# Two weight loads at the start of a graph network stack: issued by ScalarE in a second queue

## The chip, the cores and the metric

The kernel runs on one Trainium2 chip, on eight of its cores at once. Each core has a matrix engine (TensorE, PE in the rows), VectorE (DVE), ScalarE (ACT), GpSimd (POOL), a sync engine (SP) and 16 DMA engines that move data between the chip's main memory and the on-chip buffer. An engine works through its own list of instructions in order and waits on semaphores where it needs another's result. The metric is the device time in microseconds (us) of the slowest core.

## What is computed

Four graph layers, each behind a layer norm and a ReLU and each added to its input `x` of 128 graphs with 128 nodes of 128 features:

```python
h = jnp.maximum(_layernorm(x, axis=-1), 0.0)
x = x + _L0_gnn_ref(h, adj, ...)   # 8-head graph attention: feat_proj = h @ fc_w + fc_b, softmax(leaky(q + k^T) masked), @ fp_w, sigmoid
h = jnp.maximum(_layernorm(x, axis=-1), 0.0)
x = x + _L1_gnn_ref(h, adj, ...)   # graph attention with one head
h = jnp.maximum(_layernorm(x, axis=-1), 0.0)
x = x + _L2_gnn_ref(h, adj, ...)   # (1 + eps) h + adj @ h, then two dense layers
h = jnp.maximum(_layernorm(x, axis=-1), 0.0)
x = x + _L3_gnn_ref(h, adj, ...)   # five steps of message passing with a GRU cell
return x
```

The first attention layer is rearranged: the weights `fc_w` and `fp_w` of a head are multiplied once into one matrix G of that head, and `fc_w` with the query and key vectors into `wk` and `wq`. These products are the first use of the weights in this case.

## The kernel before

Each core takes 16 graphs, in four groups of four. For every engine an order is written out by hand (the table `ORDER`): a list of steps such as `HT:0,0`, and the engine's block goes through its list and issues each step's instructions with the waits on semaphores that the step needs. Nothing reorders them.

The loads are not in the table. The sync engine issues all of them at the start, in the order of its block: x of group 0 (`load_x(0)`), the pack `first_sb` (the identity, the query and key vectors, biases and constants), a small row of biases, then `fc_w` in two halves into `fc_sb[:, 0]` with a semaphore each (`fc_loaded[0]` and `[1]`), the adjacency of group 0, `fp_w` into `fc_sb[:, 1]` (`fp_loaded`), and the other groups and weights. All use the one queue of the sync engine.

The first steps of the engines, which the prediction speaks of (line numbers as in the profile):

- TensorE: `PH` (L524) is 21 products of zeros. `HT:0,0` (L588) transposes the normed group 0 and waits for `h_normed` and `first_sb`. `PB` (L554 to L557) is four tiny products. `PQ` (L544) multiplies `fc_w` by the query and key vectors and waits for `fc_loaded`. `PG:0`, `PG:1` (L533) multiply `fc_w` by `fp_w`. `KQ:0` (L512 to L514) gives keys and queries. `PO` (L567, L568) is the product of the bias `fcb_rep` with `fp_w`.
- ScalarE: `PX` (L811 to L816), `PF` (L827) and `PK:0` (L820, L822) spread constants out of `first_sb`. `LA:0,0` (L870) norms group 0 from `xw`, with `ln_shift` and `ln_rstd` of GpSimd, and signals `h_normed`. The table of its functions is loaded ahead of `PX`, behind `PX`'s wait for GpSimd's zeros.
- VectorE: `LN:0,0` (L1252, L1255) takes the moments of group 0, then `AL:0` and `AM:0` (L1311, L1306) make masks from the adjacency.
- GpSimd: zeros and constants (L1056 to L1064), then `ln_rstd` and `ln_shift` (L1084 to L1093).

Of the kernel before, what the change touches and what calls it, by code (L numbers as in the profile page):

```python
# [198 lines left out]
def adj_gnn_stack_kernel(nc, x, adj, first_pack, fc_pack, row_pack, spread_pack, weight_pack, gru_pack, out):  # L199
    f32, f16 = mybir.dt.float32, mybir.dt.float16  # L200
    ALU, ACT, AX = mybir.AluOpType, mybir.ActivationFunctionType, mybir.AxisListType
    (tensor_order, placed), (scalar_order, _), (gpsimd_order, _), (vector_order, _) = (
        steps_of(ORDER[engine]) for engine in ("tensor", "scalar", "gpsimd", "vector"))
    orders = {"scalar": scalar_order, "gpsimd": gpsimd_order, "vector": vector_order}

    ctx = ExitStack()
    with ctx:
# [3 lines left out]
        def signal(name, unit=1):  # L211
            return Signal(ctx.enter_context(nc.semaphore(name)), unit)
# [62 lines left out]
        fc_loaded, fp_loaded = [signal(f"fc_loaded{half}", 16) for half in range(2)], signal("fp_loaded", 16)  # L275
# [76 lines left out]
        def four(ap):  # L352

            return ap.rearrange("p (b j) -> p b j", b=GB)
# [39 lines left out]
        with ExitStack() as early:  # L394
            fc_sb = early.enter_context(nc.sbuf_tensor("fc_sb", [128, 2, HEADS, D], f32))
# [78 lines left out]
        with nc.Block() as block:  # L474
            @block.sync
            def _(sp):

                def load_x(g):
                    sp.dma_start(four(xw[:, g, :]), x[g * GB:(g + 1) * GB].rearrange("b n d -> n b d"))\
                        .then_inc(x_loaded[g].sem, 16)  # L480

                def load_adj(g):
                    sp.dma_start(four(adj_in[:, g, :]), adj[g * GB:(g + 1) * GB].rearrange("b n d -> n b d"))\
                        .then_inc(adj_loaded[g].sem, 16)

                load_x(0)
                sp.dma_start(first_sb[:, :], first_pack).then_inc(first_loaded.sem, 16)
                sp.dma_start(row_sb[:, :], row_pack).then_inc(row_loaded.sem, 16)
                for half in range(2):
                    sp.dma_start(fc_sb[:, 0, 4 * half:4 * half + 4], fc_pack[0, 4 * half:4 * half + 4].rearrange("h p d -> p h d"))\  # L490
                        .then_inc(fc_loaded[half].sem, 16)
                load_adj(0)
                sp.dma_start(fc_sb[:, 1], fc_pack[1].rearrange("h p d -> p h d")).then_inc(fp_loaded.sem, 16)
                load_x(1)
                load_adj(1)
                load_x(2)
                sp.dma_start(weight_sb[:, :], weight_pack).then_inc(weights_loaded.sem, 16)
                load_adj(2)
                sp.dma_start(gru_sb[:, :].rearrange("p (l d) -> p l d", d=D), gru_pack.rearrange("l p d -> p l d")).then_inc(gru_loaded.sem, 16)
                load_x(3)  # L500
                load_adj(3)
                sp.dma_start(b2_sb, spread_pack.partition_broadcast(128)).then_inc(spread_loaded.sem, 16)

                sp.wait_ge(*out_stored.at(S))

            @block.tensor
            def _(pe):
# [8 lines left out]
                for st in tensor_order:  # L516
# [57 lines left out]
                    elif kind == "PW":  # L574
                        l = st[1]
                        pe.wait_ge(*gru_loaded.at(0))
                        for free in bank_free(st):
                            pe.wait_ge(*free)
                        mm(bank_of(st)[:, 0:3 * D], gru_sb[:, cols(l)], wihT_sb, start=True, stop=True)\
                            .then_inc(wih_product.sem, 1)  # L580
                    elif kind == "HT":
                        _, n, g = st
                        pe.wait_ge(*first_loaded.at(0))
                        pe.wait_ge(*h_normed[n].at(g))
# [218 lines left out]
            @block.scalar  # L803
            def _(act):
                a = nc.scalar
                for st in scalar_order:
                    kind = st[0]
                    if kind == "PX":
# [20 lines left out]
                    elif kind == "PG":  # L829
                        half = st[1]  # L830
# [24 lines left out]
                    elif kind == "PW":  # L855
                        l = st[1]
                        act.wait_ge(*wih_product.at(l))
                        a.activation(wih_hi[:, l, :], bank_of(st)[:, 0:3 * D], ACT.Copy).then_inc(wih_hi_ready.sem, 1)
                    elif kind == "LA":
                        _, n, g = st  # L860
                        act.wait_ge(*ln_shift[n].at(scalar_normed[n].index(g)))
                        if g >= RHN[n]:
# [35 lines left out]
                    elif kind == "U":  # L898
                        b, half = st[1:]
# [22 lines left out]
                    elif kind == "PT":  # L922
                        b, half = st[1:]
# [127 lines left out]
            def _(pool):  # L1051
                p = nc.gpsimd
                for st in gpsimd_order:
# [18 lines left out]
                    elif kind == "PL":  # L1072
                        src, hi, lo = split_weights[st[1]]
                        pool.wait_ge(*w_hi_ready.at(st[1]))
                        p.tensor_tensor(lo[:, :], src, hi[:, :], ALU.subtract).then_inc(w_lo_ready.sem("gpsimd"), 1)
                    elif kind == "LN":
                        _, n, g = st
                        pool.wait_ge(*ln_moments[n].at(GB * g + GB - 1))
                        if n == 0 and g == 0:
# [484 lines left out]
```

## Time and profile before

| what | us |
|---|---|
| median of three runs | 249.39 |
| the runs | 247.78, 249.39, 251.5 |
| the profiled execution | 248.04 |
| its span on core 7, the slowest | 246.0 |
| spans of the eight cores | 243.9 to 246.0 |
| TensorE busy on core 7 | 233.2 (95%) |

The span is the time from a core's first to its last instruction; the profiled execution took 2.04 us more than the longest of them. A row of the timeline gives the start, the duration, the engine, the line, the operation with its output and input tiles, and in brackets how long the engine had been idle before it and what ended that. SPq and ACTq rows are DMA issues: their duration is that of the issue, not of the transfer. PEclk is the granted clock of TensorE as a share of 2.4 GHz.

### The profile page before, as it was taken

How to read it: one execution, taken by the hardware profiler on the slowest of the kernel's cores; microseconds unless marked ns; L12 is line 12 of the kernel's file. 1: busy time of each engine (PE TensorE's matmuls, PEld its weight loads, DVE VectorE, ACT ScalarE, POOL GpSimd, SP SyncE). 2: the span in 40 equal slices, each digit the busy share in tenths (PEclk: the TensorE clock that was granted, in tenths of full speed). 3: DMA queues.
4: the chain of work that ended last, by engine and by line, in shares of the span. 5: the costliest groups of instructions: out<-in, count | busy, mean ns of one | idle time of the engine just before them, and what ended most of it. 6: DMA issues, size and time to landing. Idle time of an engine off the chain costs nothing.

```text
span 246.0 us, 5689 instructions; the slowest of 8 cores (243.9 to 246.0 us)
## 1 busy us (share of the span) xinstructions
PE 233.2 (95%) x1689; PEld 160.1 (65%) x1689; DVE 215.4 (88%) x734; ACT 202.8 (82%) x546; POOL 128.7 (52%) x149
## 2 busy tenths in 40 slices
PE   7699868999999999999999999999999999999993
PEld 3597346885879697797698575565465555645571
DVE  2366999999999999899997889799979899788995
ACT  4538999999999999999996786988869876966870
POOL 4145499578699888753746557262111502063063
PEclk9859999999999999999999999999999999999999
DMA  4895000000000000000000000000000000000014
GB/s 133 210 235 143 3 0 3 1 1 4 0 4 0 3 3 0 0 3 1 4 0 3 0 1 3 0 3 1 0 3 1 3 0 0 3 0 1 3 43 129
DMA packets 9951, 5.82 MB, mean 24 GB/s; under 512 B 321, under 2 KB 9793, under 8 KB 9922
## 3 DMA queue, kind: packets, MB, share of 16 engines
q1 hardware_dynamic: 7794, 4.42, 7.1%
q10 hardware_dynamic: 2128, 1.05, 1.5%
q8 instruction: 14, 0.23, 0.4%
q14 instruction: 15, 0.12, 0.2%
HBM read 4.42 MB, written 1.05 MB: 22 GB/s over the span
## 4 chain that ended last, share of the span: by engine, by line
PE 82%; DVE 8%; ACT 4%; issue 3%; POOL 1%; DVEq 0%; ACTq 0%; POOLq 0%
PE banks L512 14%; PE banks L514 14%; PE banks L513 14%; PE banks L656 12%; PE banks L645 5%; PE banks L764 3%; PE banks L751 3%; PE banks L524 2%; DVE logit L1328 2%; PE banks L624 2%; PE banks L698 2%; PE banks L533 1%; PE banks L709 1%; PE banks L544 1%; PE banks L588 1%
## 5 line engine op out<-in xcount | busy, mean ns | idle before, releaser
L919 ACT ACTIVATE prob<-prob,negmax 128x128 f32<-128x128 f32 x128 | 49.8, 405 | 0.1
L1134 POOL TENSOR_TENSOR prob<-prob,rowinv 128x512 f32<-128x512 f32 x30 | 34.0, 1152 | 10.2 <-DVE rowinv L1352 10.0
L656 PE MATMUL banks<-u_t,probT 128*128 128x128 f32 x256 | 31.3, 277 | 0.0
L656 PEld LDWEIGHTS banks<-u_t,probT 128*128 128x128 f32 x256 | 30.1, 192 | 1.3 <-DVE probT L1358 0.2
L1328 DVE CUSTOM_DVE_ANT_0 logit<-banks,l_mask_t 128x128 f32<-128x128 f32 x128 | 28.0, 284 | 1.0 <-PE banks L624 1.0
L1182 POOL TENSOR_TENSOR hs_lo<-hs,hs_hi 128x512 f16<-128x512 f32 x10 | 12.5, 1251 | 30.0 <-DVE hs_hi L1506 12.0
L919 ACT ACTIVATION_READ_ACCUMULATOR prob<-prob,negmax 128x1 f32 x128 | 26.1, 204 | 0.0
L512 PE MATMUL banks<-agg_hi_t,wih_hi 128*128 128x512 f16 (+1 forms) x63 | 23.2, 369 | 0.4 <-DVE agg_lo_t L1445 0.4
L512 PE MATMUL banks<-hs_hi,whh_hi 128*128 128x512 f16 (+1 forms) x63 | 23.2, 369 | 0.1
L514 PE MATMUL banks<-hs_hi,whh_lo 128*128 128x512 f16 (+1 forms) x63 | 23.2, 369 | 0.0
L514 PE MATMUL banks<-agg_hi_t,wih_lo 128*128 128x512 f16 (+1 forms) x63 | 23.2, 369 | 0.0
L513 PE MATMUL banks<-hs_lo,whh_hi 128*128 128x512 f16 (+1 forms) x63 | 23.2, 369 | 0.0
L513 PE MATMUL banks<-agg_lo_t,wih_hi 128*128 128x512 f16 (+1 forms) x63 | 23.2, 369 | 0.0
L1173 POOL TENSOR_TENSOR hs<-diff_t,rn_t 128x512 f32<-128x512 f32 (+1 forms) x8 | 9.4, 1184 | 21.2 <-DVE diff_t L1490 21.0
L987 ACT ACTIVATE nat<-banks 128x1024 f16<-128x1024 f16 x16 | 16.0, 1022 | 5.1 <-PE banks L751 4.9
L1252 DVE BATCH_NORM_STATS2 ln_stats_t<-xw 128x6 f32<-128x128 f32 x64 | 13.8, 278 | 5.1 <-DMA xw<-in_x 5.0
L1089 POOL TENSOR_TENSOR ln_rstd_t<-ln_var_t,minus_half 128x4 f32<-128x4 f32 x16 | 17.2, 1074 | 1.3
L645 PE MATMUL banks<-first_sb,prob 128*128 128x128 f32 x128 | 16.5, 273 | 0.5 <-DVE q_rows L1283 0.4
L1032 ACT ACTIVATE rn_t<-rn_t,weight_sb 128x512 f32<-128x512 f32 (+1 forms) x21 | 14.5, 700 | 2.9 <-DVE rn_t L1472 2.7
L1169 POOL TENSOR_TENSOR diff_t<-diff_t,z_t 128x512 f32<-128x512 f32 (+1 forms) x5 | 5.8, 1167 | 20.3 <-DVE diff_t L1478 18.7
L1478 DVE TENSOR_TENSOR diff_t<-hs,rn_t 128x512 f32<-128x512 f32 (+1 forms) x20 | 13.0, 663 | 3.7 <-ACT rn_t L1032 3.5
L645 PEld LDWEIGHTS banks<-first_sb,prob 128*128 128x128 f32 x128 | 14.4, 141 | 2.2 <-POOL prob L1134 0.7
(215 smaller groups left out, 676.2 us busy)
## 6 DMA issues: line engine op xcount, KB each, us to landing
xw<-in_x SPq DMA_DIRECT2D x4, 256.0 KB, 7.0
adj_in<-in_adj SPq DMA_DIRECT2D x4, 256.0 KB, 7.5
out<-xw ACTq DMA_DIRECT2D x3, 256.0 KB, 2.4
weight_sb<-in_weight SPq DMA_DIRECT2D x1, 589.5 KB, 8.0
fc_sb<-in_fc SPq DMA_DIRECT2D x2, 256.0 KB, 6.0
fc_sb<-in_fc SPq DMA_DIRECT2D x1, 512.0 KB, 8.0
gru_sb<-in_gru SPq DMA_DIRECT2D x1, 512.0 KB, 9.8
out<-xw ACTq DMA_DIRECT2D x2, 128.0 KB, 2.3
```

What stands on the lines that cost most here:

```text
L512: mm(dst, a_hi, b_hi, start=start, stop=False)
L513: mm(dst, a_hi, b_lo, start=False, stop=False)
L514: return mm(dst, a_lo, b_hi, start=False, stop=stop)
L645: last = nc.tensor.transpose(bank_of(st, half)[:, cols(h)], prob[:, b % RP, cols(4 * half + h)], ident)
L656: last = mm(bank_of(st)[:, 0:D], probT[:, b % RPT, cols(h)], u_t[:, b % RU, cols(h)], start=(h == 0), stop=(h == HEADS - 1))
L919: a.activation(prob[:, b % RP, cols(h)], prob[:, b % RP, cols(h)], ACT.Exp, scale=sign, bias=negmax[:, b % RP, h:h + 1], accum_out=rowsum[ ...
L987: a.activation(nat[:, s % RN, :], bank_of(st)[:, :].bitcast(f16), ACT.Copy)\
L1032: a.activation(rn_t[:, s % RR, part_of(s)], rn_t[:, s % RR, part_of(s)], ACT.Tanh, bias=bih_sb[:, 2:3])\
L1089: p.tensor_tensor(ln_rstd_t[n][:, g % 2, :], ln_var_t[n][:, g % 2, :], minus_half[:, :], ALU.pow)\
L1134: p.tensor_tensor(four(prob[:, b % RP, c]), four(prob[:, b % RP, c]), rowinv[:, b % RP, 4 * half:4 * half + 4].unsqueeze(2) .broadcast_to( ...
L1252: v.bn_stats(ln_stats_t[n][:, g % 2, b, :], xw[:, g, cols(b)])
L1328: last = v.tensor_tensor_reduce(logit[:, b % RT, cols(h)], two_banks(st)[:, cols(h)], l0_mask[:, g % 2, cols(j)], -1.0, 3e38, ALU.add, ALU ...
```

## The change

The two loads of `fc_w` are taken out of the sync engine's block and put at the head of ScalarE's block. They have the same sources, destinations and semaphores.

```diff
                 sp.dma_start(row_sb[:, :], row_pack).then_inc(row_loaded.sem, 16)
-                for half in range(2):
-                    sp.dma_start(fc_sb[:, 0, 4 * half:4 * half + 4], fc_pack[0, 4 * half:4 * half + 4].rearrange("h p d -> p h d"))\
-                        .then_inc(fc_loaded[half].sem, 16)
                 load_adj(0)
                 sp.dma_start(fc_sb[:, 1], fc_pack[1].rearrange("h p d -> p h d")).then_inc(fp_loaded.sem, 16)
...
             @block.scalar
             def _(act):
                 a = nc.scalar
+                for half in range(2):
+                    act.dma_start(fc_sb[:, 0, 4 * half:4 * half + 4], fc_pack[0, 4 * half:4 * half + 4].rearrange("h p d -> p h d"))\
+                        .then_inc(fc_loaded[half].sem, 16)
                 for st in scalar_order:
```

The sync engine's list behind x of group 0, as a difference (- before, + after; line numbers behind the cut are three lower after the change, so that the load of `fp_w` is L493 before and L490 after):

```order
 L487 DMA first_sb<-in_first 128x150
 L488 DMA row_sb<-in_row 1x514
-L490 DMA fc_sb<-in_fc 128x4x128 x2
 L483 DMA adj_in<-in_adj 128x4x128
-L493 DMA fc_sb<-in_fc 128x8x128
+L490 DMA fc_sb<-in_fc 128x8x128
 L479 DMA xw<-in_x 128x4x128
```

The pair of `fc_sb` halves is gone from between the bias row and the adjacency, and all later loads move up by two places. At the head of ScalarE's list the pair comes in:

```order
-L803 UNCONDITIONAL_BRANCH
+L800 UNCONDITIONAL_BRANCH
+L804 DMA fc_sb<-in_fc 128x4x128 x2
 L811 ACT_TABLE_LOAD
 L811 ACTIVATE fcb_sb_kq<-first_sb 128x64
```

It stands ahead of the load of the function table, with no wait of its own. The lists of TensorE, VectorE and GpSimd keep their order.

## Rows read from the trace of the kernel before

**Rows 1.** The page's list of engines: busy us, share of the span, instructions.

```profile
PE 233.2 (95%) x1689; PEld 160.1 (65%) x1689; DVE 215.4 (88%) x734; ACT 202.8 (82%) x546; POOL 128.7 (52%) x149
```

**Rows 2.** The view of the cores: span and mean granted clock.

```profile
core 6: 243.9 us, clock 0.993
core 7: 246.0 us, clock 0.986
```

**Rows 3.** Timeline of core 7, 0 to 12 us: start, us, engine, line, operation.

```profile
0.73 0.42 SPq L479 DMA_DIRECT2D xw<-in_x  x1
1.20 0.49 SPq L487 DMA_DIRECT2D first_sb<-in_first  x1
...
2.20 0.93 SPq L490 DMA_DIRECT2D fc_sb<-in_fc  x2
...
2.86 1.28 ACT L811 ACT_TABLE_LOAD   x1 [2.86 <-POOL fcb_sb_kq L1061]
...
3.72 0.83 SPq L493 DMA_DIRECT2D fc_sb<-in_fc  x1
...
4.54 0.26 ACT L811 ACTIVATE fcb_sb_kq<-first_sb 128x64 f32<-128x64 f32 x1 [0.39 <-DMA first_sb<-in_first]
...
7.06 0.20 POOL L1093 TENSOR_TENSOR ln_shift_t<-ln_negmean_t,ln_rstd_t 128x4 f32<-128x4 f32 x1
...
7.67 1.64 ACT L870 ACTIVATE hn<-xw,ln_shift_t,ln_rstd_t 128x128 f32<-128x128 f32 x4
...
9.80 0.43 DVE L1311 TENSOR_SCALAR l_mask_t<-adj_in 128x512 bf16<-128x512 f32 x1 [4.36 <-DMA adj_in<-in_adj]
```

**Rows 4.** Timeline of core 7, 7 to 33 us, TensorE.

```profile
9.41 0.63 PE L588 MATMUL banks<-first_sb,hn 128*128 128x128 f32 x4 [1.98 <-issue]
...
10.84 3.40 PE L544 MATMUL banks<-first_sb,fc_sb 128*128 128x2 f32 x16
...
14.10 3.76 PE L533 MATMUL banks<-fc_sb 128*128 128x128 f32 x16
...
17.66 0.50 PE L512 MATMUL banks<-hT_hi,wq_hi 128*128 128x512 f16 x1
...
19.09 2.00 PE L567 MATMUL banks<-fc_sb,fcb_rep 128*128 128x128 f32 x16
```

**Rows 5.** Timeline of core 6, 0 to 20 us, ScalarE and TensorE.

```profile
4.15 0.26 ACT L811 ACTIVATE fcb_sb_kq<-first_sb 128x64 f32<-128x64 f32 x1
...
9.01 0.63 PE L588 MATMUL banks<-first_sb,hn 128*128 128x128 f32 x4 [1.05 <-issue]
...
10.44 2.07 PE L544 MATMUL banks<-first_sb,fc_sb 128*128 128x2 f32 x16
12.37 3.54 PE L533 MATMUL banks<-fc_sb 128*128 128x128 f32 x16
...
17.06 2.00 PE L567 MATMUL banks<-fc_sb,fcb_rep 128*128 128x128 f32 x16
```

**Rows 6.** Stretch of core 7: length, busy us (instructions), PEclk, DMA share, GB/s.

```profile
11.00:17.50 6.50, 6.50 (x32) 6.50 (x33) 4.22 (x22) 1.39 (x4) 1.69 (x5) 0.50 0.96 232
```

**Rows 7.** The same view for a stretch of core 6.

```profile
12.20:15.40 3.20, 3.20 (x16) 3.20 (x17) 2.90 (x18) 1.39 (x4) 1.56 (x4) 0.50 0.98 245
```

**Rows 8.** The same view for two stretches of core 7 in the loads.

```profile
2.00:3.50 1.50, 1.50 (x5) 0.54 (x4) 0.00 (x0) 0.64 (x1) 0.91 (x7) 1.00 0.78 228
...
4.50:9.00 4.50, 2.94 (x14) 1.14 (x12) 0.87 (x7) 4.43 (x10) 1.58 (x4) 1.00 0.80 202
```

**Rows 9.** DMA issues of core 7: count, KB each, median us to landing; then the least, median and longest of the fc loads.

```profile
fc_sb<-in_fc SPq DMA_DIRECT2D x2, 256.0 KB, 6.0
fc_sb<-in_fc SPq DMA_DIRECT2D x1, 512.0 KB, 8.0
...
DMA to landing us min/median/max: 5.6/6.3/8.0
```

**Rows 10.** Timeline of core 7, 226 to 246 us, a DMA issue of ScalarE.

```profile
235.25 0.42 ACTq L1046 DMA_DIRECT2D out<-xw  x1
```

## The prediction

> **What bounds the kernel now.** I read the page first: PE is busy 95% of the span [rows 1], so a gain or a loss has to reach PE's row of work. Next comes the view of the cores [rows 2]: the eight spans lie between 243.9 us (core 6) and 246.0 us (core 7), and the slowest of them is the time. The work is the same on all cores, so I asked where those 2.1 us arise, and the timelines of the two cores answer it in their first 20 us. The first product that uses G's bias input, L567 (step `PO`), starts at 19.09 on core 7 and at 17.06 on core 6 [rows 4, 5]: 2.03 us apart, nearly the whole difference of the spans. From that place on both cores need the same time: 246.0 - 19.09 = 226.91 and 243.9 - 17.06 = 226.84 us. So **the start of L567 plus 226.9 us is the span**, and whatever the change does to the start of L567 arrives at the end unshortened. That is the reading on which everything below rests.
>
> What sets L567? PE works through its list in order. Behind the warm-up it stands idle until L588 (`HT:0,0`), at 9.41 on core 7 with 1.98 us of idle time ahead of it [rows 4]. The profile puts no name on that wait; in the code it is for `h_normed`, and ScalarE's row L870 that makes it ends at 7.67 + 1.64 = 9.31 [rows 3]. ScalarE in turn has no gap from 4.54 on, where it began with `first_sb` as soon as that had landed ("0.39 <-DMA first_sb"), and the other input of L870, GpSimd's `ln_shift`, was there at 7.06 + 0.20 = 7.26, so 0.41 us before it was needed. **The path is: `first_sb` lands, 4.87 us later (4.54 to 9.41) PE starts L588, then L544 at 10.84, L533 at 14.10, L512 at 17.66, L567 at 19.09.** On core 6 the same path starts at 4.15, where the load of the function table ends (2.86 + 1.28 = 4.14), and L588 starts at 9.01 [rows 5].
>
> The weights that the change moves, `fc_sb[:, 0]`, are not on this path. Their two loads are issued from 2.20 on and land 6.0 us later in the median, the longest 6.3 us, so before 9.5 [rows 3, 9]; their first reader L544 starts at 10.84, right behind PE's small products, with no idle time ahead of it [rows 4]. The third fc load lands 8.0 us after its issue at 3.72, so at 11.7, and its reader L533 starts at 14.10.
>
> The last thing to see is the clock. After its idle time TensorE's granted clock falls to 0.50 (1.2 of 2.4 GHz): on core 7 it is 0.50 from 11.0 to 17.5 [rows 6], on core 6 for the shorter stretch 12.2 to 15.4 [rows 7]. L544 takes 3.40 us at the low level on core 7 and 2.07 on core 6, which had the full clock for it. This makes 1.33 of the 2.03 us; 0.40 is the later start of L588, and the rest lies in L533 and the turn from one to the next.
>
> **The change part by part.** *Removed from SP:* two issues, 0.93 us together [rows 3]. Everything behind them in SP's list is issued 0.93 us sooner: adjacency 0, the third fc load, x 1 and so on. Who waits for these? VectorE for adjacency 0 at 9.80, after 4.36 us of idle time [rows 3], but what it makes there are masks, which only steps behind L567 in PE's list need. The bytes in front of adjacency 0 are also the same as before (x 0, `first_sb`, `fc` are all ahead of it or beside it). I cost it at nothing; the cover is VectorE's idle time, and without it there would at most be 0.93 us to win.
>
> *Added to ScalarE:* two issues ahead of its first instruction. One issue of this engine took 0.42 us [rows 10], two took SP 0.93 us. ScalarE leaves the starting barrier with SP, whose first issue is at 0.73, so they end at about 1.7, and the table load waits for GpSimd until 2.86 [rows 3]. Some 1.2 us of that cover remain: cost nothing, 0.9 us if ScalarE had been busy.
>
> *Moved: the data.* This is the part with a price. Before, x 0 (256 KB) and `first_sb` (75 KB), 339 kB in all, were alone at the head of the one queue: from 2.00 to 3.50 the engines moved 228 GB/s x 1.5 us = 342 kB, just those bytes [rows 8]. fc's rows came behind. Now fc's 524 kB start at the same time in a second queue. No row of this trace shows loads from two queues at once, so I bound it. Below, nothing of fc gets in front and `first_sb` lands as before, 0 (a gain is the second rival). Above, all of fc goes ahead: 524 kB / 228 = **2.3 us**. With equal shares 339 kB of fc lie between: 339 / 228 = 1.5 us, and less, since the 228 contain the start of the stream. I take **1.2 us**, the middle of the two ends. x 0 is delayed as well, by about 262 / 228 = 1.15 us with equal shares, but has the 0.41 us of slack, so `first_sb` still comes last.
>
> Of the rules on this: the Trainium skill, DMA: Bandwidth & Descriptors, section "Issuing engines are not separate DMA queues", says that DMAs of different engines run on the same 16 DMA engines and interleave, and that issuing from several engines only saves the sequencer's issue time; its section "Queues, rings and completion order" lets each DMA engine take turns between the queues. By that the second queue adds no bandwidth and `first_sb` gives up half; the sum would be the 1.5 us of equal shares, and this trace cannot show it.
>
> *What follows on PE:* ScalarE's 4.87 us are unbroken, so L588 goes from 9.41 to 10.6 on core 7 and PE's idle time from 1.98 to 3.2 us. *The clock:* on the slow core L544 and L533 already run at 0.50 throughout, so they cannot get dearer. Two things can still move. If the clock comes back at 17.5 as now, 1.2 us later work has more of L533 behind that point: about 1.2 us of it then take half, -0.6. If it stays low further, L512 to L567 (17.66 to 19.09, 1.4 us) take twice as long, +1.4, and L567's own 2.00 us another 2.0. No row shows a longer low stretch than 6.5 us. I take **+0.3 us**, nearer to the lower end, since on both cores the clock came back while, or right after, L533's dense products ran.
>
> **Sum:** +1.2 + 0.3 = +1.5 us on the slowest core. The profiled execution took 248.04 us, 2.04 more than its span; it becomes 249.5. The three runs have their median at 249.39, 1.35 above the profiled one, and lie between 247.78 and 251.5; on the median the forecast is 249.39 + 1.5 = **250.9 us**.
>
> **The rivals.** *One: nothing happens.* ScalarE's rows come so late, or take so little, that `first_sb` lands as before. For it: x 0 and `first_sb` were through by 3.5, early, and the moved weights have over 1 us of slack on PE. Against it: both queues start with the same barrier, and the DMA share from 4.5 to 9 is 0.80, so the engines have little to spare. It gives 249.4, and it is also the case in which the change does nothing that counts.
>
> *Two: faster.* `first_sb` landed at 4.5 on core 7, 1 us after the bytes ahead of it had been moved. If SP's shorter list lets its last part land sooner, the chain starts at 4.15, the end of the table load, as on core 6. L588 is then at 9.02, and with a shorter idle time the clock falls later, as on core 6: L567 at 17.06, -2.0 us, 247.4 on the median. It decides at one point: `first_sb` is there by 4.15 on all eight cores. For it: core 6 was that fast before. Against it: the new queue competes in exactly those microseconds.
>
> *Three: slower than forecast.* The longer idle time keeps the clock at 0.50 through L512 to L567 and into the products behind: +1.2 + 1.4 + some of the 2.0, in all +2.6 to +4, with 3.4 taken 252.8. It decides where the clock has not come back by the end of L533. For it: idle time of 2 us instead of 1 doubled the low stretch from core 6 to core 7. Against it: dense products stand there.
>
> **How the numbers follow.** Forecast (250.0 to 251.9): 0.50. Nothing happens (249.4): 0.18. Three (252.0 to 253.4): 0.20. Two (247.4): 0.12. The range leaves out rival two and the far end of rival three, and is 248.2 to 253.0. What a measurement of this kernel can tell from no change is about 2%, 5 us: below 244.4 or above 254.4. Faster 0.02, from rival two with the fastest run; slower 0.04, from the upper bound of 2.3 us with rival three's clock; within 2% 0.94.
>
> **What would show it.** On the slowest core ScalarE's first row on `first_sb` at about 5.7 instead of 4.54, with a wait on the DMA of some 1.6 us ahead of it on every core; L588 at 10.6, PE's idle time 3.2; `fc_sb` in a ScalarE queue issued at 0.73; L544 with no wait ahead of it; L567 at about 20.6; the span 226.9 us more than that. Were ScalarE's start unchanged, the term of 1.2 us is wrong; were it late and L567 not, the clock paid it back. VectorE's wait for adjacency 0 may shrink without any effect on the end.

## The result, and the profile after

The changed kernel takes 252.97 us (median of 4 runs, 252.56 to 253.82) against 249.10 of the kernel before (median of 4, 247.78 to 251.5). The ratio is 1.0168, 95% interval [1.0117, 1.0219]: slower by 1.7%, 3.9 us on the medians. The ratio and its interval are of fast runs alone, which is why it lies a little above the 1.0155 of the medians. The forecast was +1.5 us; the direction was right, the size was not.

The profiled execution after the change is the slowest of its four and that of before, at 248.04, lies near the fast end, so the two are 5.8 us apart. What follows takes those 5.8 us apart; the step on the medians is about two thirds of them.

The page of the profiled execution (253.82 us, core 0 the slowest: busy us and share of the engines, then the chain that ended last, by line):

```profile
PE 235.0 (93%) x1689; PEld 161.7 (64%) x1689; DVE 215.3 (85%) x734; ACT 202.2 (80%) x546; POOL 128.6 (51%) x149
...
PE banks L509 14%; PE banks L511 14%; PE banks L510 14%; PE banks L653 12%; PE banks L642 5%; PE banks L761 3%; DMA first_sb<-in_first 3%; PE banks L748 3%; PE banks L621 2%; PE banks L695 2%; PE banks L530 1%; PE banks L706 1%; PE banks L541 1%; PE banks L585 1%; ACT hn L870 1%
```

PE is as busy as before within 1.8 us [rows 1], and a transfer has come into the chain: 3% of the span is "DMA first_sb". Three of the cores (span, mean granted clock):

```profile
core 0: 251.8 us, clock 0.969
core 1: 248.7 us, clock 0.975
core 2: 246.8 us, clock 0.983
```

All eight are slower than the 243.9 to 246.0 of before [rows 2], but by very different amounts: core 2 is the fastest, core 0 the slowest. The timeline of core 0 (start, us, engine, line, operation, in brackets the idle time ahead and what ended it; PE's lines are three lower than before, so L585 is L588, L541 L544, L530 L533, L509 L512 and L564 L567):

```profile
0.73 1.06 ACTq L804 DMA_DIRECT2D fc_sb<-in_fc  x2
...
5.73 0.87 DVE L1252 BATCH_NORM_STATS2 ln_stats_t<-xw 128x6 f32<-128x128 f32 x4 [5.73 <-DMA xw<-in_x]
...
8.61 0.26 ACT L811 ACTIVATE fcb_sb_kq<-first_sb 128x64 f32<-128x64 f32 x1 [4.47 <-DMA first_sb<-in_first]
...
13.47 1.09 PE L585 MATMUL banks<-first_sb,hn 128*128 128x128 f32 x4 [6.12 <-issue]
...
16.07 3.58 PE L541 MATMUL banks<-first_sb,fc_sb 128*128 128x2 f32 x16
...
19.50 3.76 PE L530 MATMUL banks<-fc_sb 128*128 128x128 f32 x16
...
23.06 0.63 PE L509 MATMUL banks<-hT_hi,wq_hi 128*128 128x512 f16 x1
...
25.10 2.00 PE L564 MATMUL banks<-fc_sb,fcb_rep 128*128 128x128 f32 x16
```

ScalarE waited 4.47 us for `first_sb` and began at 8.61, where core 7 before began at 4.54 [rows 3]: 4.07 us later. L585 follows 4.86 us behind it, as before (4.87), so also 4.06 us later, at 13.47. L564 starts at 25.10, 6.01 us later than the 19.09 of [rows 4]. So 4.06 us came from the data, and 1.95 us more arose between L585 and L564; from there on the core was 0.2 us shorter than core 7 before. The view of the DMA issues of core 0 (count, KB each, median us from issue to landing) names the transfer:

```profile
fc_sb<-in_fc ACTq DMA_DIRECT2D x2, 256.0 KB, 7.8
...
first_sb<-in_first SPq DMA_DIRECT2D x1, 75.0 KB, 7.4
```

`first_sb`, 75 KB, took 7.4 us; before it was issued at 1.20 and read at 4.54, so 3.3. The same two rows of core 1, the neighbour of core 0 (I take the cores in pairs, 0/1, 2/3, 4/5, 6/7; why is seen below):

```profile
4.66 0.87 DVE L1252 BATCH_NORM_STATS2 ln_stats_t<-xw 128x6 f32<-128x128 f32 x4 [4.66 <-DMA xw<-in_x]
...
5.86 0.26 ACT L811 ACTIVATE fcb_sb_kq<-first_sb 128x64 f32<-128x64 f32 x1 [1.72 <-DMA first_sb<-in_first]
```

Here x of group 0 is 1.07 us earlier than on core 0 and `first_sb` 2.75. In this execution one core of each pair is late: x of group 0 is read at 5.73, 6.37, 6.45 and 6.75 on cores 0, 3, 4 and 7, and at 4.31 to 4.66 on cores 1, 2, 5 and 6 (before 3.54 to 4.12 on all). Which core of a pair is late seems to change between executions: in the third run core 0 had a span of 245.3 us and core 1 of 250.6.

Stretches of core 0 (length, busy us of PE, PEld, DVE, ACT, POOL, then PEclk, DMA share, GB/s):

```profile
0.00:8.59 8.59, 6.04 (x21) 2.31 (x21) 1.25 (x8) 1.28 (x1) 3.75 (x17) 1.00 0.60 146
2.00:2.50 0.50, 0.50 (x2) 0.15 (x1) 0.00 (x0) 0.00 (x0) 0.50 (x3) 1.00 0.10 23
10.00:12.00 2.00, 0.00 (x0) 0.00 (x0) 1.53 (x4) 1.96 (x4) 0.00 (x0) 0.72 0.91 235
12.00:18.00 6.00, 4.53 (x21) 4.53 (x22) 1.60 (x9) 1.37 (x4) 1.56 (x4) 0.50 0.87 206
18.00:24.00 6.00, 6.00 (x27) 5.39 (x28) 2.71 (x13) 2.04 (x6) 1.15 (x3) 0.50 0.66 180
24.00:26.00 2.00, 2.00 (x22) 1.73 (x21) 0.86 (x2) 0.61 (x2) 1.39 (x3) 0.87 0.00 0
```

The same view for core 1:

```profile
2.00:2.50 0.50, 0.50 (x2) 0.15 (x1) 0.00 (x0) 0.00 (x0) 0.50 (x3) 1.00 0.62 184
```

for core 6, up to the landing of its `first_sb`:

```profile
0.00:5.58 5.58, 4.28 (x11) 1.53 (x12) 1.02 (x6) 1.28 (x1) 2.38 (x14) 1.00 0.59 142
```

and for core 7 of the kernel before, up to the same event:

```profile
0.00:4.53 4.53, 3.23 (x9) 1.19 (x10) 0.41 (x3) 1.28 (x1) 2.38 (x14) 1.00 0.38 106
```

Two things are to be seen. First, between 2.0 and 2.5 us the DMA engines of core 0 are at 0.10, those of core 1 at 0.62: the stream of the late core begins about half a microsecond later (0.10, 0.05, 0.13 and 0.12 on the four late cores, 0.53 to 0.62 on the others). That is less than the 1.1 to 2.3 us by which x of group 0 comes later than on the other core of the pair. Second, the bytes that had moved when `first_sb` landed: before, 4.53 us x 106 GB/s = 480 kB; now 5.58 x 142 = 792 kB on core 6 and 8.59 x 146 = 1,254 kB on core 0. That is 312 and 774 kB more, where equal shares of the two queues would add 339 kB and the whole of fc 524 kB.

The clock on core 0 is 0.72 from 10 to 12 us, and 0.50 from 12 to 24, that is from before L585 until behind L530; before, it was 0.50 from 11.0 to 17.5 [rows 6], and L588 and the four tiny products of `PB` still had the full clock. From L585 to L541 now takes 2.60 us (1.43 before), from L541 to L530 3.43 (3.26), from L530 to the first L509 3.56 (3.56), from there to L564 2.04 (1.43): +1.17 +0.17 +0.00 +0.61 = +1.95 us.

### The profile page after: what moved, and what is told of

The parts are those of the page before. It is cut to its first block, busy times and chain, and to the rows that moved or that the text cites. A ratio compares the mean times of both kernels' runs of the same rounds, so it can differ in the third digit from the quotient of the medians.

```text
span 251.8 us, 5689 instructions; the slowest of 8 cores (246.8 to 251.8 us)
## 1 busy us (share of the span) xinstructions
PE 235.0 (93%) x1689; PEld 161.7 (64%) x1689; DVE 215.3 (85%) x734; ACT 202.2 (80%) x546; POOL 128.6 (51%) x149
## 3 DMA queue, kind: packets, MB, share of 16 engines
q1 hardware_dynamic: 6738, 3.89, 6.1%
HBM read 4.42 MB, written 1.05 MB: 22 GB/s over the span
## 4 chain that ended last, share of the span: by engine, by line
PE 77%; ACT 8%; DVE 6%; issue 4%; DMA 3%; POOL 0%; DVEq 0%; SPq 0%; ACTq 0%
PE banks L509 14%; PE banks L511 14%; PE banks L510 14%; PE banks L653 12%; PE banks L642 5%; PE banks L761 3%; DMA first_sb<-in_first 3%; PE banks L748 3%; PE banks L621 2%; PE banks L695 2%; PE banks L530 1%; PE banks L706 1%; PE banks L541 1%; PE banks L585 1%; ACT hn L870 1%
## 5 line engine op out<-in xcount | busy, mean ns | idle before, releaser
L919 ACT ACTIVATION_READ_ACCUMULATOR prob<-prob,negmax 128x1 f32 x128 | 25.2, 197 | 0.0
L509 PE MATMUL banks<-agg_hi_t,wih_hi 128*128 128x512 f16 (+1 forms) x63 | 23.2, 369 | 0.4 <-DVE agg_lo_t L1445 0.4
L509 PE MATMUL banks<-hs_hi,whh_hi 128*128 128x512 f16 (+1 forms) x63 | 23.2, 369 | 0.1
L511 PE MATMUL banks<-agg_hi_t,wih_lo 128*128 128x512 f16 (+1 forms) x63 | 23.2, 369 | 0.0
L511 PE MATMUL banks<-hs_hi,whh_lo 128*128 128x512 f16 (+1 forms) x63 | 23.2, 369 | 0.0
```

The costliest lines, as they stand in the source:

```text
L509: mm(dst, a_hi, b_hi, start=start, stop=False)
L511: return mm(dst, a_lo, b_hi, start=False, stop=stop)
L919: a.activation(prob[:, b % RP, cols(h)], prob[:, b % RP, cols(h)], ACT.Exp, scale=sign, bias=negmax[:, b % RP, h:h + 1], accum_out=rowsum[ ...
```

## The experiments

Ratios are against runs of the kernel before on the same chip. The start of L567 and of ScalarE's first row on `first_sb` is read on every core.

### Is it the bytes, the second queue, or the moment it starts?

**Half the bytes.** Only half 0 on ScalarE, half 1 where it was before (difference against the kernel before):

```diff
-                for half in range(2):
+                for half in range(1, 2):
                     sp.dma_start(fc_sb[:, 0, 4 * half:4 * half + 4], ...
...
             def _(act):
                 a = nc.scalar
+                for half in range(1):
+                    act.dma_start(fc_sb[:, 0, 4 * half:4 * half + 4], ...
```

> Only the first half of the weights is issued by ScalarE, the second stays in the sync engine's queue. Theory S (fc's rows take the DMA engines' time that x of group 0 and first_sb had alone; the delay goes with the bytes beside them): half the bytes, about half the delay, first_sb seen by ScalarE on the slowest core at about 6.3 instead of 8.6 (before 4.5), about 251 us. Theory Q (a second queue hurts by itself, whatever it carries): first_sb at 8 or later on the slowest core and about 253 us, as with both halves.

Measured: 251.92 us, ratio 1.0123 [1.0080, 1.0166]. Cores 0 and 1, the first readers of x of group 0 and of `first_sb`:

```profile
4.31 0.87 DVE L1255 BATCH_NORM_STATS2 ln_stats_t<-xw 128x6 f32<-128x128 f32 x4 [4.31 <-DMA xw<-in_x]
...
5.65 0.26 ACT L814 ACTIVATE fcb_sb_kq<-first_sb 128x64 f32<-128x64 f32 x1 [1.51 <-DMA first_sb<-in_first]
```

```profile
6.54 0.87 DVE L1255 BATCH_NORM_STATS2 ln_stats_t<-xw 128x6 f32<-128x128 f32 x4 [6.54 <-DMA xw<-in_x]
...
7.23 0.26 ACT L814 ACTIVATE fcb_sb_kq<-first_sb 128x64 f32<-128x64 f32 x1 [3.08 <-DMA first_sb<-in_first]
```

`first_sb` is read at 5.04 to 6.15 on the even cores and at 6.58 to 7.33 on the odd ones; x of group 0 at 4.10 to 4.43 and at 6.12 to 6.58. The latest `first_sb`, 7.33, lies between the 6.3 of the one theory and the 8 of the other. With half the bytes about three quarters of the loss remain. The delay isn't proportional to what the second queue carries, and the pattern of the pairs is as strong as with all of it.

**All bytes, no second queue.** Both halves at the head of SP's list, ahead of x of group 0:

```diff
+                for half in range(2):
+                    sp.dma_start(fc_sb[:, 0, 4 * half:4 * half + 4], ...
                 load_x(0)
                 sp.dma_start(first_sb[:, :], first_pack).then_inc(first_loaded.sem, 16)
```

> One queue, both halves ahead of x of group 0 and first_sb in the sync engine's list: all 524 kB are in front. By bytes alone first_sb moves by about 524/228 = 2.3 us plus 0.9 us of issues, at most 3, to 6.8 to 7.5 on all cores, with little spread between the cores, and the time is 252 to 253 us. If the spread of the changed kernel (5.4 to 8.6) comes from two queues competing, this kernel has its cores within 1 us of each other; if it comes from the cores competing for the memory, the spread is here too.

Measured: 254.95 us, ratio 1.0251 [1.0199, 1.0303]. Core 0:

```profile
0.73 0.97 SPq L487 DMA_DIRECT2D fc_sb<-in_fc  x2
...
2.29 0.51 SPq L490 DMA_DIRECT2D first_sb<-in_first  x1
...
7.32 0.87 DVE L1252 BATCH_NORM_STATS2 ln_stats_t<-xw 128x6 f32<-128x128 f32 x4 [7.32 <-DMA xw<-in_x]
7.57 0.26 ACT L811 ACTIVATE fcb_sb_kq<-first_sb 128x64 f32<-128x64 f32 x1 [3.42 <-DMA first_sb<-in_first]
```

On the eight cores `first_sb` is read at 7.46 to 9.36, 3.3 to 5.2 us later than the 4.15 of before; 6.8 to 7.5 was expected. Of this, 1.09 us is its own later issue (2.29 instead of 1.20), which the change doesn't have. The other 2.2 to 4.1 us are what 524 kB ahead of it cost; I had priced them at 2.3 us and called that the upper bound. No core begins its stream as late as the late cores of the change: the DMA share from 2.0 to 2.5 is 0.33 to 0.72 on all. But the cores are not alike here either. The eight lie 1.9 us apart (3.2 in the change), and the two cores of a pair 0.2 to 1.9 us, so a part of the spread is there without a second queue. The late cores of the change lose about as much as if the weights had been put first.

**Second queue, next to no bytes.** Of the kernel before, only the 2 KB row of biases is moved to ScalarE:

```diff
-                sp.dma_start(row_sb[:, :], row_pack).then_inc(row_loaded.sem, 16)
...
             def _(act):
                 a = nc.scalar
+                act.dma_start(row_sb[:, :], row_pack).then_inc(row_loaded.sem, 16)
```

> The kernel before with only the 2 KB row of biases issued by ScalarE at the very start; the second queue exists and begins in the first microsecond, but carries next to nothing. Theory (the loss needs the bytes of the second queue in the first microsecond): first_sb and x of group 0 land as before, 4.1 to 4.6 and 3.5 to 4.2, and the time is within 0.5 us of the kernel before. Rival (a second queue that begins together with the first is enough): one core of each pair begins its stream half a microsecond late, first_sb is at 5 or more there, and the time rises by 1 to 3 us.

Measured: 248.48 us, ratio 1.0005 [0.9984, 1.0025]. Core 0, one of the two latest in this execution, the issue and the first reader of `first_sb`:

```profile
0.73 0.53 ACTq L805 DMA_DIRECT2D row_sb<-in_row  x1
...
4.87 0.26 ACT L811 ACTIVATE fcb_sb_kq<-first_sb 128x64 f32<-128x64 f32 x1 [0.73 <-DMA first_sb<-in_first]
```

`first_sb` is read at 4.15 to 4.94 on the eight cores. The later end of that is 0.3 us beyond what I had expected (x of group 0, at 3.43 to 4.60, 0.4), but no core loses a microsecond, and the time is the same. A second queue that carries only 2 KB costs nothing that can be measured here.

**75 KB in the second queue.** Only `first_sb` itself is moved to ScalarE's head:

```diff
-                sp.dma_start(first_sb[:, :], first_pack).then_inc(first_loaded.sem, 16)
...
             def _(act):
                 a = nc.scalar
+                act.dma_start(first_sb[:, :], first_pack).then_inc(first_loaded.sem, 16)
```

> Only first_sb (75 KB) is issued by ScalarE at the start, all else as in the kernel before. Theory S (bytes beside each other): first_sb is there before the table load ends, so ScalarE starts at 4.15 on all cores; x of group 0 is later by its 75 KB, 0.3 us, which the 0.4 us of slack take; 248 to 249 us. Theory Q (two queues that begin at the same moment make one core of a pair begin 0.5 us late and land its x about 2 us late, whatever they carry): x of group 0 at 5.5 or later on four cores, one of each pair, and 250.5 to 252 us.

Measured: 248.72 us, ratio 1.0041 [1.0017, 1.0065]. Core 7, the latest:

```profile
0.73 0.44 ACTq L805 DMA_DIRECT2D first_sb<-in_first  x1
...
5.44 0.26 ACT L811 ACTIVATE fcb_sb_kq<-first_sb 128x64 f32<-128x64 f32 x1 [1.30 <-DMA first_sb<-in_first]
...
5.77 0.87 DVE L1252 BATCH_NORM_STATS2 ln_stats_t<-xw 128x6 f32<-128x128 f32 x4 [5.77 <-DMA xw<-in_x]
```

Here `first_sb` and x of group 0 start side by side. `first_sb` is read at 4.15 to 5.44, where 4.15 on all cores was expected, and x at 3.89 to 5.77, on one core later than 5.5 and not on one of each pair. A small loss, no gain: taken together, the two loads that the path waits for don't come sooner in two queues.

**The same queue and bytes, 1.04 us later.** ScalarE waits for one of GpSimd's first constants ahead of its issues:

```diff
             def _(act):
                 a = nc.scalar
+                act.wait_ge(*zeroed.at(1))
                 for half in range(2):
                     act.dma_start(fc_sb[:, 0, 4 * half:4 * half + 4], ...
```

> The changed kernel with ScalarE's two issues behind GpSimd's second zeros, at about 1.75, when the sync engine has issued x of group 0 and first_sb. Theory Q: the stream begins at 2.0 on all cores, no core of a pair lags, first_sb lands at 4.5 to 5.2 and the weights in time for their product, 249 to 250 us. Theory S: fc's rows begin 1 us later than in the changed kernel, when two thirds of x are through, so x lands at 4.0 to 4.8, first_sb at 4.8 to 5.6 on all cores, 250 to 251 us. If the weights are late instead, TensorE waits for them ahead of their first product, as with the issue at 2.8.

Measured: 248.75 us, ratio 1.0038 [1.0006, 1.0069]. Core 0, and its first stretch of data:

```profile
1.77 0.98 ACTq L805 DMA_DIRECT2D fc_sb<-in_fc  x2
...
4.36 0.87 DVE L1253 BATCH_NORM_STATS2 ln_stats_t<-xw 128x6 f32<-128x128 f32 x4 [4.36 <-DMA xw<-in_x]
...
4.52 0.26 ACT L812 ACTIVATE fcb_sb_kq<-first_sb 128x64 f32<-128x64 f32 x1 [0.38 <-DMA first_sb<-in_first]
```

```profile
2.00:2.50 0.50, 0.50 (x2) 0.15 (x1) 0.00 (x0) 0.00 (x0) 0.50 (x3) 1.00 0.85 242
```

This is the run that decides. (The profiled execution, 250.91 us, is the slowest of its ten.) The issues stand at 1.77 instead of 0.73, behind those of x of group 0 and `first_sb` (the latter ends at 1.69), nothing else differs, and 1.3 of the 1.7% are gone. x of group 0 is read at 3.54 to 4.42 on all cores, `first_sb` at 4.34 to 4.94 on six of them (5.41 and 6.04 on cores 1 and 5). What cost the time was that fc's rows start together with, or ahead of, the two loads that the path waits for. Whether the moment or the order of issue is what counts, this run doesn't tell apart.

**Later still.** The same, 2.08 us later than in the change; ScalarE's function table is loaded ahead by a copy of zeros, so that the issues don't delay it:

```diff
+                act.wait_ge(*zeroed.at(0))
+                a.activation(warm_sb[:, :], zeros[:, 0:1], ACT.Copy)
+                act.wait_ge(*zeroed.at(5))
                 for half in range(2):
                     act.dma_start(fc_sb[:, 0, 4 * half:4 * half + 4], ...
```

> Both halves stay in ScalarE's queue but are issued behind GpSimd's zeros, at about 2.8 instead of 0.7 (the table load is drawn forward to 0.7 by a one-column copy, so that the issues stand in idle time). Theory S: the rows of x and first_sb have gone by then, first_sb lands at 3.7 to 4.5 on all cores as in the kernel before, TensorE's first transpose starts at 8.7 to 9.4, and the time is that of before, 248 to 249.5 us. Theory Q: first_sb lands late and the time stays near 253 us. If the two extra issues cost ScalarE time, first_sb is seen in time but the transpose starts about 1 us later, 250 us.

Measured: 252.39 us, ratio 1.0148 [1.0095, 1.0201]. Core 3, where L542 is the L544 of before; then its DMA issue:

```profile
2.81 1.05 ACTq L808 DMA_DIRECT2D fc_sb<-in_fc  x2
...
13.26 1.84 PE L542 MATMUL banks<-first_sb,fc_sb 128*128 128x2 f32 x8 [2.88 <-DMA fc_sb<-in_fc]
...
17.17 1.87 PE L542 MATMUL banks<-first_sb,fc_sb 128*128 128x2 f32 x8 [2.07 <-DMA fc_sb<-in_fc]
```

```profile
fc_sb<-in_fc ACTq DMA_DIRECT2D x2, 256.0 KB, 12.1
```

`first_sb` is read as early as before (3.90 to 4.61 on the eight cores) and L586, the transpose, starts at 8.77 to 9.47, as before. The loss has only changed its place: in SP's queue adjacency 0, `fp_w` and x of group 1 are by now beside fc, whose halves take 12.1 us to land (8.7 at the least of the eight cores), and L542 waits 2.88 and 2.07 us for them. In the change itself they land in 5.0 to 7.8 and nobody waits for them. So the weights have little slack: they lose it if they come behind, and the path loses it if they come ahead.

### Is the clock a term of its own?

**The change with 14 more warm-up products**, so that PE's idle time ahead of L585 is nearly filled:

```diff
-WARM_UP = (12,5,4,4)
+WARM_UP = (12,5,18,4)
```

> The changed kernel with 14 more products of zeros in the third warm-up step, some 3 us, which fill TensorE's idle time ahead of its first transpose. Theory C (of the 6 us that the slowest core lost up to the bias product, 2 are the clock, which falls in the idle time): the clock stays at 1.0 longer, the way from the first transpose to the bias product shrinks from 9.6 to 11.6 us to about 8 to 9, and the time falls by 1 to 2.5 us to 250.5 to 252 us, while first_sb lands as late as in the changed kernel. If the clock plays no part: 253 us.

Measured: 250.71 us, ratio 1.0066 [1.0026, 1.0106]. Core 0:

```profile
7.22 0.26 ACT L811 ACTIVATE fcb_sb_kq<-first_sb 128x64 f32<-128x64 f32 x1 [3.08 <-DMA first_sb<-in_first]
...
12.08 0.63 PE L585 MATMUL banks<-first_sb,hn 128*128 128x128 f32 x4 [0.17 <-issue]
...
18.75 2.00 PE L564 MATMUL banks<-fc_sb,fcb_rep 128*128 128x128 f32 x16
```

The time is in the 250.5 to 252 us of theory C; the profiled execution, 249.19, is the fastest of the ten. `first_sb` is read at 5.37 to 7.51, late as in the change.

**The kernel before with the same 14**, its partner:

> The kernel before with 14 more warm-up products on TensorE, so the partner of the run that had the change and the same 14. Theory (the data's delay and the clock are two separate terms): L588 starts late here too, near 10.4 on all cores, because the warm-up itself reaches that far, L567 follows 6.6 to 8.0 us later, and the time lies 0 to 1 us around the kernel before, so that the change's delay alone, with the clock held up in both, is worth 1.5 to 2.5 us. Rival (the longer warm-up is itself a cost that hid part of the change's price): L567 is later than 19.1 on the slowest core and the time is 1 us or more above the kernel before; then the change alone would cost under 1.5 us beside it.

Measured: 247.74 us, ratio 0.9987 [0.9970, 1.0003]. Core 0:

```profile
4.15 0.26 ACT L811 ACTIVATE fcb_sb_kq<-first_sb 128x64 f32<-128x64 f32 x1
...
10.72 0.60 PE L588 MATMUL banks<-first_sb,hn 128*128 128x128 f32 x4
...
18.77 2.00 PE L567 MATMUL banks<-fc_sb,fcb_rep 128*128 128x128 f32 x16
```

The partner's profiled execution took 251.49 us, against a median of 247.74: core 7 took some 5 us more than the others from L567 on. The rows shown are of core 0, whose span was 245.8.

With the warm-up in both, the change costs 1.0066 / 0.9987 = 1.0079, about 2.0 us (intervals combined: 0.9 to 3.0), instead of 1.7%. This is not the price of the data alone, as the first theory had it, because the longer warm-up also covers a part of the data's delay. In the partner it reaches so far that L588 starts at 10.56 to 11.83, 11.17 in the mean of the eight cores (near 10.4 was expected), and the change moves that mean by only 0.55 us, to 11.73. Without the extra products it moved it by 2.36. So the 0.9% that the warm-up takes off the loss is clock and covered delay together, and the pair doesn't say how much is which.

The share of the clock is read more directly from the two profiled executions without the extra products. In the means over the eight cores L588 moved from 9.13 to 11.48 (+2.36) and L567 from 17.83 to 21.80 (+3.97), so 2.4 us are data and 1.6 us arise behind L588. That these can be avoided is what the run with the change and the warm-up adds: there L585 to L564 takes 6.6 to 6.7 us on six cores (12.08 to 18.75 on core 0) and 8.1 on two, against 9.6 to 11.6 in the change.

**The kernel before with 6 and with 8 more**, to see if filling the idle time alone pays:

```diff
-WARM_UP = (12,5,4,4)
+WARM_UP = (12,5,10,4)
```

> The kernel before with 6 more products of zeros in the third warm-up step (1.3 us at the full clock), loads untouched. Theory C (the clock that falls in TensorE's idle time costs 1.4 to 3 us between the first transpose and the bias product in the kernel before too): idle time at most 0.7 us, the way from the first transpose to the bias product 6.7 to 8.1 us on all cores instead of 8.0 to 9.7, spans of 243 to 244.5 us, 246 to 247.5 us. If idle time and clock are not linked: 249 us, or 0.5 more where the products outlast the wait.

Measured: 248.38 us, ratio 1.0006 [0.9991, 1.0022]. For 8 more, (12,5,12,4):

> The kernel before with 8 more products of zeros (1.7 us): the idle time of the slowest cores is nearly filled, on the others the products outlast the wait by 0.5 to 1.2 us. Theory C: the clock stays at 1.0 through the bias product on most cores, first transpose at 9.4 to 10.2, bias product 6.7 us later, spans of 242.8 to 244 us, 245.5 to 247 us. If idle time and clock are not linked: 249.5 us.

Measured: 248.24 us, ratio 0.9997 [0.9966, 1.0028]. Three stretches of core 4 with 8 more, behind L588 at 9.77:

```profile
12.00:13.00 1.00, 1.00 (x10) 1.00 (x9) 0.48 (x3) 0.00 (x0) 0.00 (x0) 0.81 1.55 229
13.00:17.00 4.00, 4.00 (x20) 3.94 (x20) 3.32 (x19) 1.39 (x4) 1.92 (x6) 0.50 0.75 185
17.00:19.40 2.40, 2.40 (x16) 1.57 (x15) 0.78 (x2) 0.66 (x2) 2.20 (x3) 0.50 0.99 283
```

Neither gains anything. PE was busy without a gap here (1.00 of 1.00 us, 4.00 of 4.00, 2.40 of 2.40; no idle time ahead of L588 either), and the granted clock fell to 0.50 all the same, from within 12 to 13 us until 19.4; L567 starts at 19.43. On core 5 of the same execution, with 0.52 us of idle time ahead of L588, it did not fall (mean 1.000), and L567 starts 6.66 us behind L588, against 9.66 on core 4. That idle time alone takes the clock down, which the run with the change and 14 more had supported, fell here: it also went down while the small products of `PQ` (128x2 out, from 11.18 to 13.32 on core 4) ran in an unbroken row. What it takes to hold it up is not shown by these runs.

### Does an earlier `first_sb` help?

**One queue, `first_sb` ahead of x of group 0:**

```diff
-                load_x(0)
                 sp.dma_start(first_sb[:, :], first_pack).then_inc(first_loaded.sem, 16)
+                load_x(0)
```

> The kernel before with first_sb issued ahead of x of group 0, one queue, nothing else moved. Theory (339 kB in one queue land together, whichever is first): first_sb is there by the end of the table load, so ScalarE starts at 4.15 on all cores, x of group 0 lands 0.3 to 0.6 us later than before, which uses up its 0.41 us of slack, L588 stays between 8.9 and 9.6 and the time within 0.5 us of the kernel before. Rival (first_sb is what is late on the slowest cores): L588 moves to 9.0 on all cores, L567 to 17 to 18, and the time falls by 1 us or more.

Measured: 250.57 us, ratio 1.0093 [1.0066, 1.0120]. Core 2, the slowest:

```profile
4.15 0.26 ACT L811 ACTIVATE fcb_sb_kq<-first_sb 128x64 f32<-128x64 f32 x1
...
5.54 0.87 DVE L1252 BATCH_NORM_STATS2 ln_stats_t<-xw 128x6 f32<-128x128 f32 x4 [5.54 <-DMA xw<-in_x]
...
10.47 0.63 PE L588 MATMUL banks<-first_sb,hn 128*128 128x128 f32 x4 [2.79 <-issue]
```

ScalarE begins at 4.15 on every core, and now x of group 0 is the late one: 4.08 to 5.79. I had given it 0.3 to 0.6 us; the latest x comes 1.7 us later than the latest of before, 0.43 of it by its own later issue (1.16 instead of 0.73), and L588 starts at 10.47 instead of 9.02 on this core. Neither the theory nor its rival had that. **With the 14 warm-up products as well:**

> One queue, first_sb ahead of x of group 0, and 14 more warm-up products: no part of the change. Theory (two separate terms, as above): the order adds nothing to what the warm-up gives, 0 to 1 us around the kernel before. Rival (an early first_sb counts once the clock stays up): 1 to 2 us faster than the kernel before.

Measured: 247.74 us, ratio 0.9976 [0.9947, 1.0006]. It is the lowest ratio of all, as low as the warm-up alone, and its interval still holds 1: no version here is shown to beat the kernel before.

## Why the prediction was right in direction and wrong in size

- **"The start of L567 plus 226.9 us is the span"**: held. After the change the rest is 226.7 to 227.0 us on all eight cores (251.8 - 25.10 = 226.70 on core 0, 247.1 - 20.16 = 226.94 on core 6). It is no law: in four of the other profiled executions one core needed 228.3 to 232.0.
- **The path through `first_sb`, ScalarE's unbroken 4.87 us and L588**: held, with 4.86 us on core 0. x of group 0 was later than its slack of 0.41 us allowed for, but never the last to come in the change.
- **SP's two issues removed are worth nothing, ScalarE's two are hidden**: held. The way from L567 to the end, in which the masks of the adjacency are used, stayed as long as before. ScalarE's issues took 1.06 us, done at 1.79, and the table load stayed at 2.86. **L544 has no wait ahead of it**: held; L541 starts right behind `PB`.
- **The data, +1.2 us**: this step failed; it measured +4.07 on the slowest core. `first_sb` was read 0.9 to 1.3 us later on cores 1, 2, 5 and 6 than the 4.54 of the slowest core before, close to the 5.7 forecast, but 2.5, 2.8, 3.1 and 4.1 us later on the late cores; the slowest core sets the time. Two parts of my working were wrong. I divided bytes by 228 GB/s, a rate of the stream's first 1.5 us; the run with the weights first shows 2.2 to 4.1 us for the 524 kB that I priced at 2.3, so what I called the upper bound was none. And I reasoned about one core, where the two cores of a pair turned out not to start alike. The Trainium skill, DMA: Bandwidth & Descriptors, sections "Issuing engines are not separate DMA queues" and "Queues, rings and completion order", had it that the DMAs of different engines interleave on the same 16 DMA engines, which take turns between the queues, and I took from it that a second queue adds no bandwidth. The trace agrees on the bandwidth: over the eight cores the DMA engines moved 1,595 GB/s together between 2.0 and 4.5 us before and 1,667 after, and 1,904 with the weights first in one queue. The 1.5 us of equal shares, which I had worked out from the turns, were exceeded on every late core; there the measurement decides.
- **The clock, +0.3 us**: this step failed in size, +1.95 on the slowest core and +1.6 in the mean. I asked only where the low stretch would end. It also began earlier: after 6.12 us of idle time L585 and `PB` already ran at the low clock, +1.17 us, products that I had counted at the full one. The price I feared for the end came to +0.61 of the 1.4 (L509 to L511), and L567 itself took 2.00 us as before. That is rival three in part, for a reason that it didn't have. Its 252.8 us is close to the measured 252.97 by luck: it had 1.2 us for the data and the rest at L512 to L567 and behind.
- **Rival one (nothing happens)** and **rival two (faster)** fell: `first_sb` was read at 5.42 or later on all eight cores, 4.15 to 4.54 before, and by 4.15, the point that rival two named, on none.

What stays open: why one core of a pair begins its stream half a microsecond late when fc's rows are issued in the first microsecond. It is there in the change, with half the bytes and with the longer warm-up; it isn't in one queue, nor 1.04 us later, nor with 2 KB. Nor is it shown why x of group 0 is then up to 2.3 us later, and the two cores of a pair are unlike in one queue too, by up to 1.9 us with the weights first and 1.7 with `first_sb` first. The Trainium skill, HBM Reference, section "Specifications (TRN2)", states one memory domain for each pair of cores, so something that the pair shares is near at hand; no run here shows that the memory is the cause.

## What to carry to other kernels

The second DMA queue bought no bandwidth for the first loads here, and what it carried competed with the load that the path waits for. Issue such loads behind that one, as 1 us made the difference between 1.7% and 0.4%, and not so late that their own reader waits, as 2 us brought 1.5% back. Price bytes that get ahead by what a run with them in front shows, not by the best rate of the stream, and on the worst of the cores, not on one. When a dense engine's start is delayed, look where its low clock begins as well as where it ends: on the slowest core 1.95 of the 6.01 us arose there.

## What the runs showed of the hardware that was not expected

- In eight cores that run the same program the loads did not start alike: DMA share 0.10 against 0.62 in the same half microsecond on cores 0 and 1, and x of group 0 some 2 us apart in the run with half the bytes (4.31 and 6.54).
- A load of 75 KB issued at 1.20 us landed when 1,254 kB had moved on its core (480 kB before), more than it, x of group 0, the biases and all of fc together: 339 + 2 + 524 = 865 kB. So bytes of loads that were issued behind it had moved before it was complete.
- The granted clock fell to 0.50 on a core whose TensorE had no idle time ahead (8 more warm-up products), and stayed at full speed on another in the same execution, which had 0.52 us of it.
